# Second norm of an adaLN attention + MoE block: who normalises, what is transposed, and where scale and shift are applied

**Profiler page.** How to read it: one execution, slowest core, us unless ns; L and a number is a source line. 1 busy time by engine, 2 the same in 40 slices (tenths; PEclk the granted TensorE clock), 3 DMA queues, 4 the chain that set the end, 5 groups by cost and what they waited for, 6 DMA issues and landing times.

```text
span 333.3 us, 5977 instructions
## 1 busy us (share of the span) xinstructions
PE 270.8 (81%) x1665; PEld 210.1 (63%) x1666; DVE 232.5 (70%) x900; ACT 164.7 (49%) x518; POOL 204.9 (61%) x255
## 2 busy tenths in 40 slices
PE   3897989898889888887967999999999989785000
PEld 3274357575767457654844899899898879674000
DVE  0467568898889968997798865644544778554990
ACT  4042272357535572268322556556656667565540
POOL 6704114865886586837755775566656578785981
PEclk9997899999999999999989899999999999999555
DMA  7929200216626246941146885465557878869793
GB/s 265 343 80 367 76 1 6 76 50 173 171 99 191 77 146 210 288 106 63 65 134 201 240 224 174 145 189 160 166 176 215 240 236 269 244 203 353 270 352 127
DMA packets 41436, 59.78 MB, mean 179 GB/s; under 512 B 5092, under 2 KB 29880, under 8 KB 41404
## 3 DMA queue, kind: packets, MB, share of 16 engines
q1 hardware_dynamic: 34312, 39.91, 41.6%
q0 software_dynamic: 6528, 17.90, 14.9%
q10 hardware_dynamic: 564, 1.59, 1.4%
HBM read 33.57 MB, written 25.80 MB: 178 GB/s over the span
## 4 chain that ended last, share of the span: by engine, by line
PE 42%; DVE 30%; DMA 12%; issue 5%; POOL 4%; ACT 3%; SPq 0%; POOLq 0%; DVEq 0%; ACTq 0%
PE bank L1253 13%; PE bank L914 6%; PE bank L1263 6%; DMA p_win<-slots 5%; PE bank L1110 4%; DMA slots<-h_sb,slot_i 3%; DVE bank L1776 3%; DVE h_sb L1396 3%; PE bank L1051 2%; PE bank L1130 2%; DVE st L1370 2%; PE bank L1076 2%; POOL slots L609 2%; DMA ys<-pt_win,row_i 2%; PE bank L957 2%
## 5 line engine op out<-in xcount | busy, mean ns | idle before, releaser
L609 POOL DMA_INDIRECT slots<-h_sb,slot_i x64 | 63.4, 990 | 33.5 <-DVE slot_i L1467 18.2
L1253 PE MATMUL bank<-ht,v_wide 128*128 128x128 f32 x576 | 77.1, 277 | 0.2 <-DVE xs L1418 0.2
L1253 PEld LDWEIGHTS bank<-ht,v_wide 128*128 128x128 f32 x576 | 71.0, 194 | 0.7 <-DVE xs L1418 0.6
L664 POOL DMA_INDIRECT ys<-pt_win,row_i x40 | 38.8, 969 | 20.9 <-ACT pt_win L692 14.9
L692 ACT ACTIVATE ht<-bank 128x256 f32<-128x256 f32 x104 | 39.7, 381 | 18.0 <-PE bank L914 17.6
L1765 DVE TENSOR_TENSOR act_t<-bank,sg 128x128 f32<-128x128 f32 x72 | 20.8, 289 | 39.5 <-ACT sg L861 39.0
L1263 PE MATMUL bank<-w_dn,act_t 128*128 x144 | 43.4, 384 | 0.9 <-DVE act_t L1765 0.8
L664 POOL DMA_INDIRECT ys<-y_more,row_i x32 | 30.9, 966 | 18.7 <-ACT y_more L692 17.3
L1110 PE MATMUL bank<-w_route,ht 128*128 128x272 f32 x128 | 38.4, 425 | 4.6 <-ACT ht L692 2.5
L914 PE MATMUL bank<-ident,p_win 128*128 128x128 f32 x198 | 36.1, 278 | 4.5 <-DMA p_win<-slots 3.5
L914 PEld LDWEIGHTS bank<-ident,p_win 128*128 128x128 f32 x198 | 26.3, 142 | 18.9 <-DMA p_win<-slots 6.2
(11 more groups left out here) (263 smaller groups left out, 517.7 us busy)
## 6 DMA issues: line engine op xcount, KB each, us to landing
p_win<-slots SPq DMA_DIRECT2D x67, 129.0 KB
slots<-pads SPq DMA_DIRECT2D x28, 129.0 KB
xs<-in_L_attn_x_dram SPq DMA_DIRECT2D x3, 1024.0 KB
wmod_sb<-ys SPq DMA_DIRECT2D x12, 256.0 KB, 4.6
w_gu<-ys SPq DMA_DIRECT2D x10, 256.0 KB, 2.8
mod_bc<-mod_rows_out SPq DMA_DIRECT2D x4, 512.0 KB, 5.3
w_dn<-in_L_ffn_w_down_dram SPq DMA_DIRECT2D x1, 2048.0 KB, 10.0
h_sb<-ys SPq DMA_DIRECT2D x8, 256.0 KB, 4.2
```

What stands on the lines that cost most here:

```text
L609: pool.indirect_dma_start(out=slots, out_offset=bass.IndirectOffsetOnAxis(ap=slot_i[:, k, j:j + 1], axis=0), in_=h_sb[:, j, :], in_offset= ...
L664: pool.indirect_dma_start(out=ys, out_offset=bass.IndirectOffsetOnAxis(ap=row_i[:, col:col + 1], axis=0), in_=y_sb[y], in_offset=None).the ...
L1253: last = mm(bank[2 + k % 2][:, half * P:(half + 1) * P], w_now[:, k, c, half * M:(half + 1) * M], ht[:, k, c, :], start=(c == 0), stop=(c ...
```

**Starting point.**

| | us |
|---|---|
| time before, median of 3 runs (330.71 to 332.87) | 332.12 |
| profiled execution, time | 335.14 |
| its span in the trace | 333.3 |
| TensorE matmul busy | 270.8 (81%) |
| VectorE busy | 232.5 (70%) |
| GpSimd busy | 204.9 (61%) |
| ScalarE busy | 164.7 (49%) |

**Task.**

```python
mod = (_silu(L0_c) @ L0_wmod).reshape(L0_c.shape[0], 6, 1, -1)
sa, ca, ga, sb, cb, gb = (mod[:, 0], mod[:, 1], mod[:, 2], mod[:, 3], mod[:, 4], mod[:, 5])
...
h = _layernorm(x, axis=-1) * (1 + ca) + sa
x = x + ga * _L0_attn_ref(h, L0_attn_Wq, L0_attn_Wk, L0_attn_Wv, L0_attn_Wo)
h = _layernorm(x, axis=-1) * (1 + cb) + sb
x = x + gb * _L0_ffn_ref(h, L0_ffn_gate_w, L0_ffn_w_gate, L0_ffn_w_up, L0_ffn_w_down, L0_ffn_ws_gate, L0_ffn_ws_up, L0_ffn_ws_down)

# in _moe, on x = h:
shared = jax.nn.silu(x @ ws_gate) * (x @ ws_up) @ ws_down
scores = jax.nn.sigmoid(x.astype(jnp.float32) @ gate_w.T.astype(jnp.float32))
topk_w, topk_idx = jax.lax.top_k(scores, TOP_K)          # TOP_K = 2 of E = 16 experts
```

**Change tried.** ScalarE makes the whole normalised tile `x_hat = x * rstd - mean * rstd` (VectorE for the last tile of a batch). TensorE transposes `x_hat`, directly behind the previous tile's router product, and ScalarE's eviction of the transpose applies scale and shift as per-partition columns, in two halves. These columns are made in set-up by four small transposes of the modulation. The row tile for the scatter is made apart: GpSimd multiplies with the scale row, and the shift row is added by GpSimd for tiles 0 to 3 of a batch and by VectorE for tiles 4 to 7. The modulation of the attention's transposed tile moves from VectorE to ScalarE. Loads of expert weights wait for transposes where they waited for row tiles. The small logits move from bank 0 to bank 7.

```diff
+        def row_no(b, j):
+            return b * TPB + j
+        shifts = ["00", "10", "30"] + [f"{n}{b}" for b in range(1, B) for n in (0, 1)]
+        BY_POOL = GROUP
...
@@ GpSimd
-            def scale(b, j):
-                pool.wait_ge(S["x_centred"], scale_no(b, j) + 1)
-                pool.tensor_tensor(scaled[:, j, :], scaled[:, j, :], mbc(b, CB), ALU.mult).then_inc(S["x_scaled"], 1)
+                row = h_sb[:, j, 0:D]
+                if j < TPB - 1:
+                    pool.wait_ge(S["x_hat"], hat_no(b, j) + 1)
+                else:
+                    pool.wait_ge(S["x_hat_last"], b + 1)
+                if b > 0:
+                    pool.wait_ge(scattered[j // 2], b * (2 * 16 * TOPK))
+                pool.tensor_tensor(row, hat(j), mbc(b, CB), ALU.mult).then_inc(S["h_scaled"], 1)
+                if j < BY_POOL:
+                    pool.wait_ge(S["h_scaled"], row_no(b, j) + 1)
+                    pool.tensor_tensor(row, row, mbc(b, SB_), ALU.add).then_inc(S["h_rows"], 1)
...
             for b in range(B):
                 rsqrt(b, 1)
-                scale(b, 2)
-                scale(b, 3)
+                scale(b, 0)
+                scale(b, 1)
                 if b > 0:
                     pool.wait_ge(S["slots_ready"], b * GPB)
-                    scatter(GROUP)
-                scale(b, 4)
-                if b > 0:
-                    scatter(GROUP + 1)
+                    scatter_pair(b - 1, GROUP)
                     pool.wait_ge(S["y_ps"], b * TPB)
                 pool.tensor_tensor(wsd_gated[:], wsd_sb[:], mbc(b, GB), ALU.mult).then_inc(S["wsd_ready"], 1)
+                scale(b, 2)
                 if b > 0:
-                    scatter(GROUP + 2)
-                scale(b, 5)
-                if b > 0:
-                    scatter(GROUP + 3)
+                    scatter_pair(b - 1, GROUP + 2)
+                scale(b, 3)
                 if b + 1 < B:
                     last_norm(b + 1)
                 if b == 0:
                     rsqrt(b, 3)
-                scale(b, 6)
+                scale(b, 4)
+                scale(b, 5)
                 pool.wait_ge(S["slots_ready"], b * GPB + 1)
-                scatter(0)
-                scatter(1)
+                scatter_pair(b, 0)
                 if b + 1 < B:
                     rsqrt(b + 1, 0)
                 rsqrt(b, 2)
-                    scale(b + 1, 0)
-                    scale(b + 1, 1)
-                scatter(2)
-                scatter(3)
+                scale(b, 6)
+                scatter_pair(b, 2)
+                scale(b, 7)
...
@@ ScalarE
             def h_copy(b, j):
                 act.wait_ge(S["tr_ps"], b * TPB + j + 1)
-                copy(ht[:, j % UNROLL, :, :].rearrange("p c n -> p (c n)"), bank[0][:, 0:D]).then_inc(S["tr_sb"], 1)
+                for c in range(C):
+                    last = act.activation(ht[:, j % UNROLL, c, :], bank[0][:, c * P:(c + 1) * P], ACT.Identity,
+                                          scale=mod_col[:, ds((3 * C + c) * B + b, 1)],
+                                          bias=mod_col[:, ds((2 * C + c) * B + b, 1)])
+                last.then_inc(S["tr_sb"], 1)
...
-            def centre(b, j):
-                act.wait_ge(S["ln_veps"], norm_no(b, norm_of(b, j)))
+            def normalise(b, j):
+                act.wait_ge(S["shift_ready"], shifts.index(f"{norm_of(b, j)}{b}") + 1)
                 if b > 0:
-                    act.wait_ge(S["h_ready"], (b - 1) * TPB + j + 1)
-                act.activation(scaled[:, j, :], xcols(b * TPB + j), ACT.Identity, bias=less_mean[:, j:j + 1])\
-                    .then_inc(S["x_centred"], 1)
+                    act.wait_ge(S["h_scaled"], row_no(b - 1, j) + 1)
+                act.activation(x_hat[:, j, :], xcols(b * TPB + j), ACT.Identity, scale=rstd[:, j:j + 1],
+                               bias=shift[:, j:j + 1]).then_inc(S["x_hat"], 1)
...
@@ TensorE
+            pe.wait_ge(S["mod_ready"], 1)
+            for s in range(2 * C):
+                last = transpose(bank[0][:, D + s * B:D + (s + 1) * B], mod[:, (3 * C + s) * P:(3 * C + s + 1) * P])
+            last.then_inc(S["setup_ps"], 1)
...
             for b in range(B):
+                if b == B // 2:
+                    pe.wait_ge(S["cols_ready"], 1)
+                    tr(0, 0)
...
-                tr(b, 0)
-                if b > 0:
+                    tr(b, 0)
                     down(b, 0, b == 0)
                 else:
-                    small_probs_t()
                     pe.wait_ge(S["sm_gate_sb"], 1)
                 gate_up(b, 1, b == 0)
+                tr(b, 1)
+                if b == 0:
+                    small_probs_t()
...
                 gate_up(b, 4, b == 0)
+                tr(b, 4)
                 at_probs_t(b, 3)
                 at_probs_t(b, 4)
                 act_tr(b, 4, b == 0)
-                tr(b, 4)
                 down(b, 4, b == 0)
...
@@ VectorE
-            def h_tile(b, j, first):
-                ...
-                v.scalar_tensor_tensor(h_sb[:, j, 0:D], scaled[:, j, :] if j < TPB - 1 else centred[:, 0, :],
-                                       rstd[:, j:j + 1], mbc(b, SB_), ALU.mult, ALU.add).then_inc(S["h_ready"], 1)
+            def shifts_of(b, n):
+                r = normed(b, n)
+                dve.wait_ge(S["ln_rstd"], norm_no(b, n))
+                v.scalar_tensor_tensor(shift[:, r], mv[:, r, 0], -1.0, rstd[:, r], ALU.mult, ALU.mult)\
+                    .then_inc(S["shift_ready"], 1)
+            def normalise_last(b):
+                j = TPB - 1
+                dve.wait_ge(S["ln_rstd"], norm_no(b, 2))
+                if b > 0:
+                    dve.wait_ge(S["h_scaled"], row_no(b - 1, j) + 1)
+                v.tensor_scalar(x_hat_last, xcols(b * TPB + j), mv[:, j, 0:1], rstd[:, j:j + 1], ALU.subtract, ALU.mult)\
+                    .then_inc(S["x_hat_last"], 1)
+            def shift_row(b, j):
+                dve.wait_ge(S["h_scaled"], row_no(b, j) + 1)
+                row = h_sb[:, j, 0:D]
+                v.tensor_tensor(row, row, mbc(b, SB_), ALU.add)
...
                 activation(b, 4)
+                if not first:
+                    for s in scattered[:GROUP // 2]:
+                        dve.wait_ge(s, b * (2 * 16 * TOPK))
                 chosen(b * GPB)
...
                 activation(b, 6)
-                h_tile(b, 7, first)
+                normalise_last(b)
+                if b + 1 < B:
+                    shifts_of(b + 1, 0)
+                shift_row(b, 5)
                 add_y(b, 6)
...
-                if b + 1 < B:
-                    at_modulate(b + 1)
                 activation(b, 7)
+                shift_row(b, 6)
```

More of the change, by code:

```diff
@@ L124, in bass_adaln_attention_moe @@
         kt_bd = wmod_flat[:, 0:H * P].rearrange("p (c i n) -> p c i n", c=C, i=CH)
-        mod_col = sb("mod_col", [P, 2 * C * B])
+        mod_col = sb("mod_col", [P, 4 * C * B])
         GA, SB_, CB, GB = range(4)
@@ L138, in bass_adaln_attention_moe, with hat_no, hat @@
             norms += [f"a{b + 1}", f"0{b + 1}", f"2{b}", f"1{b + 1}"] if b + 1 < B else [f"2{b}"]
-        def scale_no(b, j):
+        def hat_no(b, j):
             return b * (TPB - 1) + j
+        def hat(j):
+            return x_hat[:, j, :] if j < TPB - 1 else x_hat_last
+        def row_no(b, j):
+            return b * TPB + j
+        shifts = ["00", "10", "30"] + [f"{n}{b}" for b in range(1, B) for n in (0, 1)]
+        BY_POOL = GROUP
         def norm_no(b, n):
@@ L197, in bass_adaln_attention_moe @@
         rstd = sb("rstd", [P, TPB])
-        less_mean = sb("less_mean", [P, TPB])
-        scaled = sb("scaled", [P, TPB - 1, D])
+        shift = sb("shift", [P, TPB])
+        x_hat = sb("x_hat", [P, TPB - 1, D])
         centred = sb("centred", [P, 2, D])
         sm_hrep = centred[:].rearrange("p a d -> p (a d)")
+        x_hat_last = centred[:, 0, :]
         sg = sb("sg", [P, UNROLL, M])
@@ L297, in bass_adaln_attention_moe @@
         const setup_ps cond_ready mod_rows mod_ready ld_wmod_rows ld_last
-        col_ready mod_out mod_first mod_in sm_gate_sb
+        col_ready cols_ready mod_out mod_first mod_in sm_gate_sb
         sm_veps sm_rs sm_xnr sm_chain sm_hr sm_kqr sm_vr sm_ps sm_sub sm_exp sm_ptr
@@ L302, in bass_adaln_attention_moe @@
         at_exp at_pt at_pts at_o at_on at_ot at_ots at_out at_x
-        ln_ch ln_veps ln_rstd x_centred x_scaled h_cent h_ready wsd_ready
+        ln_ch ln_veps ln_rstd shift_ready x_hat x_hat_last h_scaled h_rows wsd_ready
         tr_ps tr_sb gu_ps tanh_ready act_ch act_ready aps_ready act_t_sb y_ps y_added lg_ready top_ch rt_ch masks rank_ps
@@ L308, in bass_adaln_attention_moe @@
         S = {n: sem(n) for n in names}
-        COND_T, MOD_COLS, SMALL_T, MOD_GA_SB, MOD_CB_GB, SMALL_QK, SMALL_V, SMALL_GATE = range(1, 9)
+        COND_T, MOD_COLS, SMALL_T, MOD_GA_SB, MOD_CB_GB, SMALL_QK, NORM_COLS, SMALL_V, SMALL_GATE = range(1, 10)
```

(146 more changed lines are left out.)

2 lines of the change are left out of this document (removed).

**Outcome.** Run time went up by 2.0%.

The kernel after takes 338.98 us (median of 10 runs, 336.66 to 343.14) against 332.21 us (10 runs, 330.58 to 335.25): 1.0202 of the time before, 95% interval 1.0157 to 1.0248 (taken from the fast runs; the one at 343.14 us counts as slow). That is 6.8 us slower, where 6 us faster was forecast. The profiled executions lie closer together than the medians: before, 335.14 us with a span of 333.3 us, 2.9 us over its median; after, 338.18 us with a span of 336.3 us.

What follows compares the result with a forecast made beforehand. No engine was held full in the batch loop, VectorE closest; TensorE's own 31.4 us let the period of about 35 us fall by less than 4 us. 332.1 - 5.5 - 1.5 + 1 = 326.1 us, 8 in 10 between 320 and 333 us.

Steps and rivals of the forecast that it cites:

- The transpose no longer waits for VectorE's row ... and it stands one step ahead of its copy: Batch loop: the transpose was to be free of VectorE's row and earlier scatters; part of an expected 1.4 us a batch.
- The wait by which I priced this gain: Batch loop: TensorE's weight loads wait for the copy of ht, 8.6 us in three batches before the change.
- VectorE is closest: Batch loop: no engine is full, but VectorE is nearest, busy 30.6 us of 35 us, against 24.7 us for GpSimd.
- The way in which I thought it could end slower: Batch loop: half of GpSimd's added 3.6 us stays on the path, 1.2 us a batch longer, 337 us; over 1% slower: 0.11.
- ScalarE's split eviction is hidden: Batch loop: ScalarE's eviction of the transpose in two halves was to add no time.
- Set-up: Before the loop: first transpose no longer waits for the rows' DRAM round trip and the products; about 1.5 us comes forward.
- Net 3 us less: VectorE's work per batch: an estimated 5.5 us taken away, about 2.6 us added.
- 1.4 us a batch on the path: Batch loop: expected gain per batch, over four batches 5.5 us.
- I let it give back 1 us: Expert stage: same work and its own DMA waits, allowed to lose 1 us of the gain.

**Why the prediction was wrong.**

The main cause: the change puts the transpose of tile 3 of each batch directly behind the router product on TensorE, ahead of the logits of the last head group, and it moves ScalarE's work on that tile, now the whole normalisation, behind eight exponentials. Both engines run their lists in order, so TensorE stands 1.94 to 2.04 us in each of four batches (7.9 us), with work behind that was ready, and softmax waits with it. With ScalarE's normalisation of that tile moved ahead of the exponentials, and nothing else, the kernel took 333.0 us instead of 339.0 (332.0 before on the same chip). With TensorE's logits moved ahead of that transpose instead, it took 333.2 us. The stand is 6 of the 6.8 us lost; the last 1 us is not clear of noise (333.0 us is 0.9993 to 1.0062 of the time before).

Against the 326.1 us forecast the miss is 13 us. The stand is 6 of them. The other 7 us are gain that did not come even without the stand, and their cause is shown only in part.

- The failed step: "The transpose no longer waits for VectorE's row ... and it stands one step ahead of its copy", which I counted as gain alone. Moving a consumer up in one engine's list is only worth what its producer's place in another's allows, and I never laid the two lists side by side: the eight exponentials between them are 2.2 us in the trace.
- The wait by which I priced this gain, 8.6 us in three batches, was one of the weight loads. It did shrink, to 4.2 us. But TensorE's matmuls stood only 1.1 us for ht in the same three batches before the change, and 0.2 us for the row tile. By my estimate from these two waits, an earlier transpose had about 0.4 us a batch to win on TensorE; no run tests this by itself.
- "VectorE is closest" to full was misread. From 65 to 100 us of the trace before, TensorE's matmuls are busy 31.4 of 35 us and VectorE 30.6. TensorE had the least room for a new stop, and a new stop had no price in the forecast.
- The way in which I thought it could end slower was GpSimd, with 1.2 us more a batch and 337 us. The time came near, the mechanism did not: that nearness is chance. Without GpSimd's sixteen additions the kernel took 338.3 us.
- "ScalarE's split eviction is hidden" held. The two halves take 0.81 us for 0.38, but with one plain copy in their place the kernel took 340.1 us, no less.
- Set-up: I expected 1.5 us. The first router product is at 26.7 us for 29.7, so 3 us. But in the profiled execution before, TensorE's granted clock is 0.67 from 28 to 32 us and 0.50 from 32 to 36 us, while it is 1.00 there in the one after. The kernel after reaches the keys of the attention in batch 1 at 67.0 us for 70.6; part of these 3.6 us may belong to that one execution before.
- "Net 3 us less" on VectorE, 1.4 us a batch on the path: not paid, even without the stand. Then a batch took 36.9 us, for 35.6 and 37.1 us before, and VectorE was busy 30.1 us of it (60.27 us in two batches) for 31.2 and 31.8, so 1.4 us less and not 3. The row additions measured 0.41 us as priced. What I left out is that VectorE's instructions get longer beside GpSimd's row work: three small ones of the choice of experts took 2.06 us instead of 0.67. Without the stand 7.1 us passed from the instruction that builds the keys of a batch's attention to the first row maximum of its softmax, for 5.7 to 6.2 us before the change. With GpSimd's additions left out as well it was 5.75 us again, but another copy had grown from 0.17 to 1.28 us elsewhere, and the kernel stayed at 331.8 us (331.2 before on that chip). That collisions of this kind take time from VectorE is shown; how much of the missing gain they are is open.
- "I let it give back 1 us" of the expert stage: it gave back nothing, 150.6 us from the last slots to the end for 150.4.

**What to carry to other kernels.**

Before an instruction is moved up in one engine's list, find where its producer stands in the other engine's list and price what lies between; what stands behind the moved instruction pays for it, even when it needs nothing of it. When a predicted wait shrinks and the kernel still slows down, look for a new wait of one engine that recurs with the same length in every round: here 1.94 us, and moving either end of it gave back 6 us. Before a wait of the weight loads is taken as a gain, look at what the matmuls themselves wait for the same tile: here 1.1 us beside 8.6 us. Elementwise work given to GpSimd is to be priced with what it does to VectorE's instructions at that moment, not only with its own duration.

**What the runs showed of the hardware.**

The stand of TensorE before the transpose of tile 3 could cost more than its length. After the one of batch 2 (batches are numbered from 0) the granted clock of TensorE fell for between 3 and 4 us to the lower level, 1.2 GHz. Windows of the kernel after, and its timeline of TensorE there:

```profile
115.00:119.00 4.00, 2.06 (x9) 1.12 (x8) 0.71 (x3) 3.64 (x13) 3.37 (x5) 1.00 0.98 296
119.00:121.00 2.00, 2.00 (x8) 1.63 (x7) 1.50 (x6) 0.73 (x4) 1.77 (x3) 0.50 0.00 0
121.00:123.00 2.00, 2.00 (x9) 1.70 (x8) 1.45 (x7) 2.00 (x8) 1.39 (x3) 0.65 0.18 66
```

```profile
117.74 0.44 PE L949 MATMUL bank<-ident,x_hat 128*128 128x128 f32 x2 [1.94 <-ACT x_hat L780]
...
119.19 1.06 PE L949 MATMUL bank<-ident,p_win 128*128 128x128 f32 x4
```

The four transposes of p_win took 1.06 us here and 0.60 us at 81.3 us, where the clock stayed up after a stand of the same 1.94 us. The stand of batch 0 was also followed by a fall (0.62 from 40 to 42 us, 0.53 from 42 to 44 us), that of batch 3 was not. In the kernel without GpSimd's sixteen additions, with the same stands, the fall came behind the one of batch 1 (0.50 from 81 to 83 us) and not behind that of batch 2. In the kernel after, TensorE was busy 2.06 us of the 4 us before the fall in batch 2, and just as long in the same stretch of batches 1 and 3, without a fall. With ScalarE's normalisation of that tile moved ahead of the exponentials the clock was at 1.00 throughout the stretch from 65 to 135 us, and TensorE was busy 3.75 us from 115 to 119 us. The Trainium skill, "TensorE: Matmul & The Clock Gate", "What's actually happening", says that activity releases the throttle and that it follows how busy the engine has been recently. These rows agree in that both falls came behind a stand; why two of four equal stands had none they do not show.

Over the runs of the kernel after, the time goes with the mean granted clock: 336.7 us at 0.956, 338.8 us at 0.949, 341.5 us at 0.937, 343.1 us at 0.935. Those with the normalisation moved ahead lie at 331.9 to 334.5 us and 0.948 to 0.955. That the stands make the difference in clock is argued and not shown; the kernel before, without them, also has runs from 0.933 (335.3 us) to 0.950 (330.5 us).

VectorE's instruction hot (part of the choice of experts), with both inputs in SBUF, took 0.82 us beside a GpSimd addition and 0.29 us without; a copy of 8 numbers per partition took 0.16, 0.61 and 1.28 us. The Trainium skill, "SBUF — State Buffer", "Who interferes with whom", says that a VectorE instruction with two SBUF inputs contends with a GpSimd instruction that reads SBUF, and that copies in a two-port mode block against it for the whole instruction. The trace agrees for hot; whether that copy ran in such a mode no run here shows.
